# Attention pipeline of a language-model tower on one core: unpadded queries, projections two batches ahead, residual added on VectorE, ranks in six products

## Chip, core and metric

One core of a Trainium2 chip. The metric is the device time of one launch in microseconds: 424.59 us is the median of three runs of the kernel before (422.66 to 424.93). All data are 32-bit floats unless said otherwise.

## What is computed

The input is a 16x128 array of token ids, embedded into vectors of 128 numbers (that stage, `_L0_tok_ref`, isn't touched). Attention and a two-level mixture of experts follow. Cut to what matters:

```python
# x here: embedded tokens h, normalised; B, T, D, H = 16, 128, 128, 8; hd = 16
Q, K, V = (proj(W_q), proj(W_k), proj(W_v))          # heads of 16 numbers
scores = jnp.einsum('bhtd,bhsd->bhts', Q, K) / scale
attn = jax.nn.softmax(scores, axis=-1)
ctx = jnp.einsum('bhts,bhsd->bhtd', attn, V)
out = jnp.einsum('btd,ed->bte', ctx, W_o)
y = out + x                                           # the residual
y = (y - mu) * jax.lax.rsqrt(var + EPS) * ln_gamma + ln_beta
# experts: 8 groups of 8; softmax over the best 2 groups and the best 2 experts in each
h = jax.nn.relu(jnp.einsum('td,gedh->tgeh', xt, W1) + b1)
y = jnp.einsum('tgeh,gehd->tged', h, W2) + b2
```

The kernel computes only the experts picked: four per token, 8192 rows in all.

## The kernel before

Five instruction streams (TensorE, VectorE, ScalarE, GpSimd, SyncE, called PE, DVE, ACT, POOL and SP below) run side by side, each in the order written in the file, and wait for each other by semaphores (`s(name)`). There is no planner: the order of the work is that of the function `batch(b)` that each stream has.

The stages are: embedding (to about 36 us), attention with routing, batch by batch (to about 202), POOL's dispatches of the routed rows to DRAM (to 222), 128 expert tiles of 128 rows each in a loop (to 401), and the sum of the four results of each token (to 423).

A batch is one sequence of 128 tokens; two batches are a pair, whose projections are made together. The loop `for b in range(LATEST)` calls `batch(b)` for 22 values of b, 16 of them with attention. `batch(b)` works on three sequences at once: the scores of b+1, the context of b, and the output projection of b-1. Its steps, with the lines:

- `scores_for_max` (L594 to L602, PE): the scores of batch b+1, eight products with 32 rows each, one per head, into the four banks `scores`. The weights are queries, the moving data keys. Queries and keys of a head of 16 numbers stand in bands of 32 rows, the other 16 zero (`w_qk`, padded).
- `maxima` (L1230, two operations, DVE): the negated maximum of each row, for softmax.
- `max_turned` (L604, PE) transposes these into bank `turned` (`OB`), `max_copy` (ACT, L846) copies them out.
- `scores_turned` (L610 to L620, PE) makes the scores once more, transposed, and subtracts the maximum by a product with `pick_max`.
- `exps` (L848, two activations of 128x512, ACT).
- `context` (L622, PE), `context_copy` (ACT), `context_back` (L634, PE), `normed_context` (L1238, DVE), `context_out` (L640, PE), `cxT_copy` (ACT).
- `out_proj` (L646 to L650, PE): two products into `turned`: the context by `W_O`, and the identity by `xa`, which adds the residual. `residual_copy` (L873, ACT) copies the sum to `y`, and `residual_stats` (L1249, DVE) takes its statistics.
- the projections of a pair, all by way of the bank `projected` (`PB`): `pair_turned` (transposes of `xa`), `pair_queries` and `pair_keys` (two products of 256 columns each), `pair_values`, and an ACT copy behind each (L825 to L842). Even batches make queries and keys of the next pair, odd ones its values and the transposes of the pair after it. `xa`, the normalised input, comes from `normed_in` (L864, ACT) into a ring of 6.

Sequences are routed in four groups of four. `stage(b, off)` says which group is due: in batch 4(c+1)+off group c is at step off. Step 0: statistics of y (`attention_variances`) and `attention_normed` on ACT; step 1: `hidden` (L1281, DVE) and `hidden_normed` (four activations of 128x512, ACT); step 2: `router_rows`, `router_logits` (PE) and `first_picks` (DVE); step 3: `second_picks` (DVE); step 4: `router_ranks` (L669 to L683, PE), then `first_rows` and `placing` on DVE (L1335 to L1372), after which POOL's `dispatch` (L487) sends the group's rows with 16 indirect DMAs. `first_guess` is ACT's part of the standard deviation and stands ahead of `exps`. POOL's `add_beta` (L461) adds a vector to `h` once `xa` of four sequences has been made; it stands in POOL's queue ahead of `dispatch`.

`router_ranks` gives each picked (token, expert) its row: for each of five blocks of 64 columns it adds `base` (identity product, 32-bit), `ones` by `picked` of all earlier sequences of the group, and `earlier` by `picked` of its own (16-bit).

## Time and profile before

| | kernel before |
|---|---|
| median of three runs | 424.59 us (422.66 to 424.93) |
| profiled execution | 424.48 us |
| its span | 422.7 us, 9725 instructions |
| PE busy | 280.5 us, 66% |
| DVE busy | 261.1 us, 62% |
| ACT busy | 169.4 us, 40% |
| POOL busy | 221.2 us, 52% |
| mean granted clock of TensorE | 0.835 |

One execution was recorded. Its span runs from the first to the last instruction; the profiled execution's own time has 1.8 us more, around it. A row of the timeline gives the start, the length, engine and line of an instruction, or of several in a row with their count, and in brackets how long the engine was idle before it and what ended that. 32-bit matmuls show as two passes each, so x16 stands for eight products. The granted clock is given as a share of 2.4 GHz; 0.50 is the lower of its two levels, 1.2 GHz.

### The profile page before, as it was taken

What the parts mean: (1) busy time and instruction counts of PE and PEld (TensorE: products, weight loads), DVE (VectorE), ACT (ScalarE), POOL (GpSimd) and SP (SyncE); (2) the same over time, 40 slices, a digit from 0 to 9 for tenths busy, and PEclk for the clock granted to TensorE, in tenths of its full rate; (3) what the DMA queues carried; (4) which work ended last, traced back from release to release, by engine and by line L of the source; (5) the groups of instructions that cost most, each with busy time, mean ns of one, the idle gap of its engine ahead of it and who ended that gap; (6) DMA issues with size and microseconds to landing.
All of it is one profiled execution on the core that took longest, in us unless ns stands there. A gap on an engine that the chain in (4) does not pass through costs nothing.

```text
span 422.7 us, 9725 instructions
## 1 busy us (share of the span) xinstructions
PE 280.5 (66%) x2658; PEld 241.8 (57%) x2659; DVE 261.1 (62%) x881; ACT 169.4 (40%) x472; POOL 221.2 (52%) x271
## 2 busy tenths in 40 slices
PE   2264788878868866333000998898989989898700
PEld 1162566656647654323000988798989879787500
DVE  3999743455855866636400777687878767675237
ACT  2002255765475572230001555465556545453100
POOL 8211000100177477478673477777777777777700
PEclk9995599979989978555555899999999999999555
DMA  3899940000011011011367755553333333321077
GB/s 52 204 350 350 352 148 2 2 2 2 2 54 52 3 51 53 7 58 38 93 158 228 193 134 128 122 146 96 89 86 82 94 85 92 71 53 23 0 262 235
DMA packets 57977, 44.88 MB, mean 106 GB/s; under 512 B 9100, under 2 KB 53736, under 8 KB 57944
## 3 DMA queue, kind: packets, MB, share of 16 engines
q1 hardware_dynamic: 46168, 31.97, 27.7%
q0 software_dynamic: 6144, 8.56, 6.7%
q10 hardware_dynamic: 5632, 3.95, 3.1%
q8 instruction: 16, 0.26, 0.3%
q14 instruction: 17, 0.14, 0.1%
HBM read 30.46 MB, written 18.16 MB: 115 GB/s over the span
## 4 chain that ended last, share of the span: by engine, by line
PE 37%; DVE 20%; issue 11%; SPq 10%; DMA 8%; POOL 6%; ACT 6%; POOLq 1%; DVEq 0%; ACTq 0%
PE scores L747 4%; PE routed L757 4%; SPq L353 4%; PE context L757 4%; POOL dispatched_rows L492 3%; SPq L347 3%; DMA expert_outputs<-stage_area 3%; POOL expert_outputs L517 3%; PE scores L600 3%; DVE stage_area L1234 3%; DMA stage_area<-dispatched_rows 3%; DVE h L1495 2%; PE scores L740 2%; PE projected L572 2%; PE turned L747 2%
## 5 line engine op out<-in xcount | busy, mean ns | idle before, releaser
L517 POOL DMA_INDIRECT expert_outputs<-stage_area x128 | 126.0, 984 | 50.2 <-issue 26.8
L492 POOL DMA_INDIRECT dispatched_rows<-experts,pick_row x64 | 63.2, 987 | 40.1 <-DVE experts L1371 21.9
L1014 ACT ACTIVATE stage_area<-scores,stage_area 128x128 f32<-128x128 f32 x128 | 47.0, 368 | 67.8 <-PE scores L747 66.9
L740 PE MATMUL scores<-ident,stage_area 128*128 128x128 f32 x128 | 37.1, 290 | 37.7 <-DMA stage_area<-dispatched_rows 30.9
L1450 DVE COPY stage_area<-scores 128x128 f32<-128x128 f32 x128 | 36.1, 282 | 36.5 <-PE scores L740 36.3
L1007 ACT COPY stage_area<-experts 128x258 f32 x128 | 50.8, 398 | 8.6 <-DVE stage_area L1454 7.5
L747 PE MATMUL scores<-stage_area 128*128 128x128 f32 x256 | 53.9, 292 | 0.0
L464 POOL TENSOR_TENSOR h<-h,bet_a 128x512 f32<-128x512 f32 x4 | 5.6, 1405 | 73.2 <-ACT stage_area L870 73.2
L740 PEld LDWEIGHTS scores<-ident,stage_area 128*128 128x128 f32 x128 | 18.3, 143 | 43.4 <-issue 32.9
L747 PEld LDWEIGHTS scores<-stage_area 128*128 128x128 f32 x256 | 40.6, 198 | 1.0
L757 PE MATMUL routed<-experts,stage_area 128*128 x256 | 39.7, 278 | 0.5 <-ACT stage_area L1014 0.2
L757 PE MATMUL context<-experts,stage_area 128*128 x256 | 39.1, 275 | 0.0
L757 PEld LDWEIGHTS routed<-experts,stage_area 128*128 128x128 f32 x256 | 34.0, 193 | 1.1 <-issue 1.1
L757 PEld LDWEIGHTS context<-experts,stage_area 128*128 128x128 f32 x256 | 33.6, 191 | 0.2 <-issue 0.2
L1234 DVE TENSOR_REDUCE stage_area<-scores 128x4 f32<-128x512 f32 x32 | 20.6, 684 | 20.1 <-PE scores L600 19.9
L1461 DVE TENSOR_SCALAR stage_area<-routed,stage_area 128x128 f32<-128x128 f32 x64 | 22.4, 351 | 11.2 <-PE routed L757 9.9
L1461 DVE TENSOR_SCALAR stage_area<-context,stage_area 128x128 f32<-128x128 f32 x64 | 22.4, 351 | 10.4 <-PE context L757 9.3
L747 PE MATMUL turned<-stage_area 128*128 128x128 f32 x128 | 26.0, 285 | 0.0
L1454 DVE TENSOR_SCALAR stage_area<-turned,stage_area 128x128 f32<-128x128 f32 x64 | 22.4, 351 | 5.6 <-PE turned L747 4.5
L747 PE MATMUL projected<-stage_area 128*128 128x128 f32 x128 | 25.8, 284 | 0.0
L1454 DVE TENSOR_SCALAR stage_area<-projected,stage_area 128x128 f32<-128x128 f32 x64 | 22.4, 350 | 3.8 <-PE projected L747 3.0
L600 PE MATMUL scores<-stage_area 32*128 32x128 f32 x256 | 14.2, 345 | 12.2 <-ACT stage_area L835 6.7
(226 smaller groups left out, 569.9 us busy)
## 6 DMA issues: line engine op xcount, KB each, us to landing
experts<-in_L_ffn_W_dram SPq DMA_DIRECT2D x12, 1024.0 KB, 11.8
stage_area<-dispatched_rows SPq DMA_DIRECT2D x128, 66.0 KB, 1.9
experts<-expert_outputs SPq DMA_DIRECT2D x4, 1024.0 KB, 9.0
dispatched_rows<-pad_rows SPq DMA_DIRECT2D x57, 66.0 KB
experts<-in_L_ffn_W_dram ACTq DMA_DIRECT2D x2, 1024.0 KB, 7.9
expert_outputs<-stage_area POOLq DMA_INDIRECT x128, 2.2
experts<-in_L_ffn_W_dram SPq DMA_DIRECT2D x2, 896.0 KB, 11.8
dispatched_rows<-experts,pick_row POOLq DMA_INDIRECT x64, 2.3
```

The source lines that it names most:

```text
L492: nc.gpsimd.indirect_dma_start(x_rows, bass.IndirectOffsetOnAxis(ap=pick_row[:, c % 2, q, j:j + 1], axis=0), payload[:, c % 2, q, j, :], N ...
L517: nc.gpsimd.indirect_dma_start(y_rows, bass.IndirectOffsetOnAxis(ap=x_t[:, r, D:D + 1].bitcast(U32), axis=0), y_t[:, r, :], None, bounds_c ...
L600: ins = nc.tensor.matmul(scores[:, i, 128 * g:128 * g + 128], head(qT, b, i, g), head(kT, b, i, g), start=True, stop=True)
L740: nc.tensor.transpose(x_bank[r % 2][:, 0:128], x_t[:, r, 0:D], ident[:]).then_inc(s("xT_t_ps"), 1)
L747: nc.tensor.matmul(h_bank[k][r % 2][:, 0:128], w1[:, k, :], xT_t[:, r % 2, :], start=True, stop=True).then_inc(s(f"h_ps{k}"), 1)
L757: ins = nc.tensor.matmul(y_bank[r % 2][:, 0:128], hT_t[:, r % 2, k, :], w2[:, k, :], start=(k == 0), stop=(k == FC - 1))
L1007: nc.scalar.copy(w_now[:, r % W_BUFS, :], experts[:, bass.ds(e, 1), 0:FF + FC].squeeze(1)).then_inc(s("w1_now"), 1)
L1014: nc.scalar.activation(hT_t[:, r % 2, 0, :], h_bank[0][r % 2][:, 0:128], ACT.Relu, bias=w_now[:, r % W_BUFS, FF:FF + 1]).then_inc(s("hT0"), 1)
L1234: V.tensor_reduce(neg_max[:, b % 2, 64 * half:64 * half + 64].rearrange("p (i u) -> p i u", u=32)[:, :, 0:HB], scores[:, 2 * half:2 * half ...
L1450: V.tensor_copy(xT_t[:, r % 2, :], x_bank[r % 2][:, 0:128]).then_inc(s("xT_t"), 1)
L1454: V.tensor_scalar(hT_t[:, r % 2, 1, :], h_bank[1][r % 2][:, 0:128], w_now[:, r % W_BUFS, FF + 1:FF + 2], 0.0, ALU.add, ALU.max).then_inc(s ...
L1461: V.tensor_scalar(y_t[:, r, :], y_bank[r % 2][:, 0:128], x_t[:, r, D + 1:D + 2], None, ALU.mult).then_inc(s(f"y_tile{r % 2}"), 1)
```

## The change

Queries are no longer padded: `w_q` is 128x128, with the two heads of a band side by side, one product of 256 columns makes them, and `qT` has half the size. Keys keep their padding, with the zeros where the other head of the band stands (`w_k`). With that, `scores_for_max` has four products of 256 columns for eight of 128.

Projections are made by tables (`turned_at`, `keys_at`, `values_at`): pair 1's queries and keys before batch 0, its values in batch 0; pair 2's queries, keys and values in batch 2; of a later pair q the transposes in batch 2q-4, queries and keys in 2q-3, values in 2q-2. The ring of `xa` has 8 places, and batch 1 has four `normed_in`. Each product into the bank `projected` waits for the last reader of that bank (`projected_free`).

`out_proj` comes after `context`, writes to `projected`, columns 256 to 384, and has one product; `residual` on DVE adds `xa` to it, after both maxima. `residual_copy` is gone, and so is `max_turned`'s wait for `y`.

`router_ranks` has six products for nineteen: `base` to all five blocks at once, `earlier` to four, and `ones` by each sequence to all blocks behind it.

```diff
-    XA_RING = 6
+    XA_RING = 8
...
+        PAIRS = B // 2
+        turned_at = {1: -1, 2: 1, **{q: 2 * q - 4 for q in range(3, PAIRS)}}
+        keys_at = {1: -1, 2: 2, **{q: 2 * q - 3 for q in range(3, PAIRS)}}
+        values_at = {q: 2 * q - 2 for q in range(1, PAIRS)}
...
+            def projected_free(name, n):
+
+                if last_read[0] is not None:
+                    pe.wait_ge(s(last_read[0][0]), last_read[0][1])
+                last_read[0] = (name, n)
+
             def pair_turned(q):
                 pe.wait_ge(s("xa"), 2 * q + 2)
-
-                ge(pe, "v_heads", q)
+                projected_free("xaT", q + 1)
...
             def pair_queries(q):
                 pe.wait_ge(s("xaT"), q + 1)
+                projected_free("qT", q + 1)
+                nc.tensor.matmul(PB[:, 0:256], w_q[:], xaT[:, :], start=True, stop=True).then_inc(s("qT_ps"), 1)
+
+            def pair_keys(q):
+                projected_free("kT", q + 1)
                 for g in range(HB):
-                    ins = nc.tensor.matmul(PB[:, 256 * g:256 * g + 256], w_qk[:, 0, g, :], xaT[:, :], start=True,
-                                           stop=True)
-                ins.then_inc(s("qT_ps"), 1)
-
-            def pair_keys(q):
-                pe.wait_ge(s("qT"), q + 1)
-                for g in range(HB):
-                    ins = nc.tensor.matmul(PB[:, 256 * g:256 * g + 256], w_qk[:, 1, g, :], xaT[:, :], start=True,
+                    ins = nc.tensor.matmul(PB[:, 256 * g:256 * g + 256], w_k[:, g, :], xaT[:, :], start=True,
                                            stop=True)
                 ins.then_inc(s("kT_ps"), 1)
...
             def scores_for_max(b):
...
-                for g in range(HB):
-                    for i in range(HQ):
-                        ins = nc.tensor.matmul(scores[:, i, 128 * g:128 * g + 128], head(qT, b, i, g),
-                                               head(kT, b, i, g), start=True, stop=True)
+                for i in range(HQ):
+                    ins = nc.tensor.matmul(scores[:, i, 0:256], queries_of(b, i), keys_of(b, i), start=True, stop=True)
                 ins.then_inc(s("scores"), 1)
...
             def max_turned(b):
                 pe.wait_ge(s("neg_max"), 2 * b + 2)
 
-                ge(pe, "y", b - 1)
...
             def out_proj(b):
                 pe.wait_ge(s("cxT"), b + 1)
-                nc.tensor.matmul(OB[:, 256:384], cxT[:], w_T[:, W_O, :], start=True, stop=False)
-                nc.tensor.matmul(OB[:, 256:384], ident[:], xa[:, b % XA_RING, :], start=False, stop=True
+                projected_free("y", b + 1)
+                nc.tensor.matmul(PB[:, 256:384], cxT[:], w_T[:, W_O, :], start=True, stop=True
                                  ).then_inc(s("o_ps"), 1)
...
-                for q in range(ROUTED[c] + 1):
-                    o = RB[:, NE * q:NE * (q + 1)]
-                    nc.tensor.matmul(o, ident[:], base[:], start=True, stop=False)
-                    for q2 in range(q):
-                        ins = nc.tensor.matmul(o, ones[:], picked[:, q2, :], start=False,
-                                               stop=(q == ROUTED[c] and q2 == q - 1))
-                    if q < ROUTED[c]:
-                        nc.tensor.matmul(o, earlier[:], picked[:, q, :], start=False, stop=True)
+                m = ROUTED[c]
+
+                def columns(lo):
+                    return RB[:, NE * lo:NE * (m + 1)]
+                nc.tensor.matmul(columns(0), ident[:], base[:].unsqueeze(1).broadcast_to([P, m + 1, NE]), start=True,
+                                 stop=False)
+                nc.tensor.matmul(RB[:, 0:NE * m], earlier[:], picked[:, 0:m, :].rearrange("p q e -> p (q e)"), start=False,
+                                 stop=False)
+                for q in range(m):
+                    ins = nc.tensor.matmul(columns(q + 1), ones[:],
+                                           picked[:, q, :].unsqueeze(1).broadcast_to([P, m - q, NE]), start=False,
+                                           stop=(q == m - 1))
                 ins.then_inc(s("rank_ps"), 1)
...
             def batch(b):
                 more = b + 1 < B
                 if more:
                     scores_for_max(b + 1)
+                if b < B:
+                    context(b)
                 if 0 < b <= B:
                     out_proj(b - 1)
-                if b < B:
-                    context(b)
                 for c in stage(b, 4):
                     router_ranks(c)
                 if more:
                     max_turned(b + 1)
+                for q in due(keys_at, b):
+                    pair_queries(q)
+                if b != 2:
+                    for q in due(values_at, b):
+                        pair_values(q)
                 for c in stage(b, 2):
                     router_rows(c)
...
                 for c in stage(b, 2):
                     router_logits(c)
-                if b % 2 == 0 and b + 2 < B:
-                    pair_keys(b // 2 + 1)
-                if b % 2 == 1 and b + 3 < B:
-                    pair_turned(b // 2 + 2)
+                for q in due(keys_at, b):
+                    pair_keys(q)
                 if b < B:
                     context_out(b)
+                if b == 2:
+                    for q in due(values_at, b):
+                        pair_values(q)
+                for q in due(turned_at, b):
+                    pair_turned(q)
...
             max_turned(0)
+            pair_turned(1)
             pe.wait_ge(s("max_set"), 1 + H)
             scores_turned(0)
-            pair_turned(1)
+            pair_queries(1)
+            pair_keys(1)
...
-                if b % 2 == 1 and b + 3 < B:
-                    normed_in(b + 3)
-                    normed_in(b + 4)
+                if b % 2 == 1:
+                    for k in range(4 if b == 1 else b + 5, min(b + 7, B)):
+                        normed_in(k)
...
+            def residual(b):
+                c = max(k for k in range(RC) if FROM[k] <= b)
+
+                ge(dve, "h1_here", c - 1)
+                dve.wait_ge(s("o_ps"), b + 1)
+                V.tensor_tensor(y[:, c % 2, b - FROM[c], :], PB[:, 256:384], xa[:, b % XA_RING, :], ALU.add
+                                ).then_inc(s("y"), 1)
...
                 if 0 < b <= B:
+                    residual(b - 1)
                     residual_stats(b - 1)
```

ACT's `batch` has the copies in the same places as PE has the products, without `residual_copy`.

## Rows read from the trace of the kernel before

**Rows 1.** Chain that ended last, in order of time: start us, us, what.
```profile
64.76 1.30 DVE stage_area L1234 x2
...
70.09 0.50 ACT stage_area L835
70.63 0.77 PE scores L600 x16
71.42 1.30 DVE stage_area L1234 x2
...
76.94 1.30 DVE stage_area L1234 x2
...
90.25 1.24 PE scores L600 x16
```

**Rows 2.** Timeline of 57 to 83 us: start us, us, engine, line, operation, out<-in.
```profile
66.27 1.03 PE L572 MATMUL projected<-stage_area,w_qk 128*128 128x256 f32 x4
...
67.44 0.50 PE L614 MATMUL scores<-stage_area 32*128 32x128 f32 x8
...
68.68 1.09 ACT L850 ACTIVATE stage_area<-scores 128x512 f32<-128x512 f32 x2 [0.77 <-PE scores L617]
...
73.69 0.50 PE L614 MATMUL scores<-stage_area 32*128 32x128 f32 x8
```

**Rows 3.** Groups by line and form, 55 to 195 us: busy us, mean ns.
```profile
L1244 DVE TENSOR_TENSOR stage_area<-context,stage_area 128x128 f32<-128x128 f32 x16 | 4.7, 291 | 0.6
...
L878 ACT COPY y<-turned 128x128 f32<-128x128 f32 x16 | 4.1, 259 | 9.1 <-PE turned L649 9.0
...
L1300 DVE TENSOR_TENSOR rt_b<-rt_a,descending 128x288 bf16<-128x288 bf16 x8 | 3.4, 425 | 0.3
```

**Rows 4.** Timeline of 30 to 59 us.
```profile
40.59 2.08 PE L579 MATMUL projected<-stage_area,w_qk 128*128 128x256 f32 x4 [0.68 <-ACT stage_area L831]
...
49.24 1.09 ACT L850 ACTIVATE stage_area<-scores 128x512 f32<-128x512 f32 x2 [2.29 <-PE scores L617]
...
51.77 1.29 DVE L1234 TENSOR_REDUCE stage_area<-scores 128x4 f32<-128x512 f32 x2
...
55.60 0.29 DVE L1244 TENSOR_TENSOR stage_area<-context,stage_area 128x128 f32<-128x128 f32 x1
...
58.73 0.17 DVE L1184 SCALAR_TENSOR_TENSOR xa_shift<-xa_mean,xa_rstd 128x12 f32<-128x12 f32 x1
```

**Rows 5.** Stretches: length, busy us of each engine, granted clock, DMA share, GB/s.
```profile
50.00:52.00 2.00, 1.53 (x24) 1.32 (x28) 1.95 (x10) 0.59 (x2) 0.00 (x0) 0.50 1.10 350
...
90.00:92.00 2.00, 1.84 (x19) 1.56 (x19) 0.46 (x1) 1.98 (x6) 0.00 (x0) 0.50 0.04 8
```

**Rows 6.** Timeline of 82 to 116 us.
```profile
83.61 1.29 DVE L1234 TENSOR_REDUCE stage_area<-scores 128x4 f32<-128x512 f32 x2 [2.21 <-PE scores L600]
...
85.02 0.68 DVE L1284 TENSOR_TENSOR y<-y,gam_a 128x512 f32<-128x512 f32 x1
...
98.81 0.46 DVE L1298 TENSOR_REDUCE top<-routed 128x36 f32<-128x288 f32 x1 [1.69 <-PE routed L665]
...
101.61 1.29 DVE L1234 TENSOR_REDUCE stage_area<-scores 128x4 f32<-128x512 f32 x2
...
104.99 1.50 POOL L464 TENSOR_TENSOR h<-h,bet_a 128x512 f32<-128x512 f32 x1 [28.92 <-ACT stage_area L870]
...
105.40 1.25 DVE L1300 TENSOR_TENSOR rt_b<-rt_a,descending 128x288 bf16<-128x288 bf16 x1
```

**Rows 7.** Timeline of 116 to 150 us.
```profile
117.78 0.29 DVE L1252 BATCH_NORM_STATS2 stats<-y 128x6 f32<-128x128 f32 x1 [0.67 <-ACT y L878]
```

**Rows 8.** Timeline of PE, 148 to 202 us.
```profile
170.19 0.66 PE L677 MATMUL routed<-base,ident 128*128 128x64 f32 x2 [3.02 <-issue]
...
173.10 0.42 PE L679 MATMUL routed<-picked,ones 128*128 128x64 bf16 x4
```

**Rows 9.** Timeline of POOL, 100 to 235 us.
```profile
202.23 1.01 POOL L492 DMA_INDIRECT dispatched_rows<-experts,pick_row  x1 [1.75 <-DVE experts L1371]
```

73 lines of the change are left out of this document (40 added, 33 removed).

## Prediction

> **What bounds the kernel now.** I read four views, in this order. The chain that ended last, in order of time [rows 1], shows that from 43 to 166 us the work is one serial loop over the 16 batches: `scores_for_max` on PE, `maxima` on DVE, `max_turned`, a copy, `scores_turned`, `exps` on ACT, the next scores. A tail that routes the last group follows, then POOL's dispatches up to 222 us, then the expert tiles. The change touches only what lies before the last dispatch, and every expert tile waits for the dispatched rows, so its gain or loss there is handed on in full. I count one thing: when the last group's dispatch starts (202.23 us, [rows 9]), by way of the starts of `maxima`.
>
> [rows 1] show what alternates: maxima start at 64.76, 71.42 and 76.94 us, so a batch that makes queries and keys takes 6.66 us and one that makes values 5.52. In the first, the scores (70.63) wait for the keys' copy that ends at 70.59, not for `exps`. The timeline [rows 2] gives the inside: with values, `scores_turned` starts 73.69-71.42=2.27 us after the maxima start, with queries 67.44-64.76=2.68; `exps` start 1.24 later (68.68-67.44) and last 1.09. With 0.15 to the scores and 71.42-70.63=0.79 to the maxima, 2.27+1.24+1.09+0.15+0.79=5.54, the measured 5.52. An ordinary batch is a chain of latencies; no engine is full. In the routing batches DVE is: in the timeline [rows 6] the picks begin at 98.81, run without a gap, and only then do the next maxima start (101.61). Last come the stretches with their granted clock [rows 5].
>
> **The steady batches.** Keys are made one batch before they are due, so their copy gates no more. One query product of 256 columns replaces two, which took 1.03 [rows 2] for four passes: 0.43 of stream stays. New on the path is the bank: queries and values are written to the `projected` bank, from which DVE now reads the residual, queued behind both maxima (1.30 [rows 1]). No row shows this operation; the nearest are DVE's 128x128 multiply out of PSUM at 291 ns and the ACT copy that it replaces at 259 ns [rows 3]. I take 0.29, same engine and shape. A product then starts 1.30+0.05+0.29+0.06=1.70 after the maxima start (now 66.27-64.76=1.51), streams 0.43, and `context_back` takes 0.31, the rest of the way from 66.27 to 67.44 (1.17-0.86): `scores_turned` at 2.44. Batches of both kinds take 2.44+1.24+1.09+0.15+0.79=5.71. Four wide products for eight in `scores_for_max` give between 0 (the same columns stream) and 0.2 (the rest of the 0.77 of [rows 1]); I take 0.06, as the columns decide: 5.65. The bounds of the bank wait are 0 and 0.35.
>
> A DVE operation out of PSUM costs 32 ns more than the ACT copy [rows 3]. The Trainium skill, "VectorE: DVE Perf Modes", Specifications, says that VectorE sits closer to SBUF and ScalarE closer to PSUM, which speaks against this move; its section on the TRN2 errata gives 120+FD cycles at 0.96 GHz, an estimate of 258 ns for this add. With 258 the interval would be 0.03 us shorter. The row decides.
>
> **The start: late by 2.5 us.** Queries and keys of pair 1 now stand in PE's queue before the second scores. The clock there is granted at 0.50, 1.2 GHz [rows 5]. Exps end at 49.24+1.09=50.33 [rows 4], 0.2 later with the added transposes; the queries' copy (0.4) follows on ACT, and the keys' products, which wait for it since both use one bank, take 2.08 [rows 4]. The second maxima start not at 51.77 but 0.2+0.4+2.08 less today's slack of 0.15 later: 54.3. Behind them on DVE come the normalised context and the moments of twelve sequences, 58.90-55.60=3.3 us [rows 4]: 54.3+1.3+1.4 (until the context is back)+3.3=60.3; today the next maxima start 0.34 after 58.90: late 1.05. In batch 1 ACT has four `normed_in` ahead of exps instead of two: 0.25 more. In batch 2 keys still gate, and the values and transposes of pair 3 stand behind them: the keys' copy ends 5.6 after the maxima start, then values 0.65, their copy 0.37, transposes 0.4, scores 0.79: 7.85 instead of 6.66. Late 2.5. No DMA is moved, and SP's queue isn't touched; POOL's memset of the weights gets smaller in a place that hides it.
>
> **Batches 3 to 7.** Batches 3 and 4 take 2x5.65 instead of 5.52+6.67 (83.61-76.94): 0.9 back, less 0.05 for copies. In batch 5, `hidden` starts 1.41 after the maxima (85.02-83.61, [rows 6]), and exps wait for its moments; with the residual and its statistics between, 1.30+0.29+0.29=1.88: +0.47. Late 2.1.
> In batch 6 PE is at 0.50 [rows 5] and full: the second `out_proj` product (0.6 at this clock) and a queries' product of twice 1.03 go, values (0.9) and some of ACT's longer queue come: I take 0.85 off until the picks start, whose 2.8 us on DVE follow. Late 1.25. In batch 7 one DVE operation takes 1.25 us (105.40) where its group's mean is 0.425 [rows 3, 6]; it lies inside POOL's `add_beta` (104.99 for 1.50). That has its input two odd batches earlier now, near 88 us, where DVE has operations of 0.16: 0.85 back, 0.2 lost to the residual. Late 0.6.
> The Trainium skill, "GPSIMD Engine Reference", Specifications, says that the two engines share SBUF interfaces and contend when a DVE instruction has two SBUF inputs; by that rule, the trace agrees, since the slow one has two.
>
> **Batches 8 to 15.** 8 and 12 are DVE's (first rows, placing), and stay: the ranks lie beside the maxima. In 9 and 13 the statistics of y waited for an ACT copy behind four normalisations (117.78, idle 0.67, [rows 7]); less what else is due, -0.25 each. Batch 10 is like 6 but mostly at full clock: -0.35. Batch 14 has no projections, only the shorter `out_proj` at the lower clock: -0.5. In 15 DVE goes from first to second picks with the residual between: +0.3. That makes 0.6-0.25-0.35-0.25-0.5+0.3=-0.45.
>
> **The ranks.** Nineteen products become six. At the lower clock the old ones take 173.52-170.19=3.33 us [rows 8]. The new ones stream 320 columns in two f32 passes; four passes of 256 took 2.08 with their tail [rows 4], 0.46 each without, so 1.15. Then 256+256+192+128+64=896 bf16 columns: four products of 64 span 0.42 [rows 8], half of it tail by my estimate, 0.055 each, 0.77 for 14 times 64. With 0.25 to the read, 2.2. I take 1.1 off for each of the last two groups, where they lie in the open: 2.2. Bounds 0.6 (weight loads exposed at each product) and 1.4. In the first two groups the maxima cover them.
>
> **The sum.** 2.5-0.85+0.47-0.85-0.65-0.25-0.35-0.25-0.5+0.3-2.2=-2.6 us. POOL has 1.75 us idle before the last dispatch [rows 9]; its dispatch of group 2 moves with that group (-1.55), so only the last 1.1 must fit into 1.75. The profiled execution takes 424.48 us (span 422.7 and 1.8 around it), the median of the runs shown 0.1 more: 421.9.
>
> **Rivals.**
> (1) The start costs less and the steady batches gain more. For it: the added products lengthen PE's unbroken work, so the clock could rise before the keys (1.03 for 2.08), and wide scores could give 0.2 in each of five batches; against it, PE still waits for ACT in between. 1.0+0.7, and 0.7 if batches 10 and 14 stay at full clock: 419.5.
> (2) The bank takes the place of the keys' copy. Products, residual and `out_proj` share one bank, so PE's product stands behind DVE's queue, and where PE is slow `out_proj` is late, hence the residual, hence the values. Batches 3, 4, 6 and 10 then gain nothing (0.85+0.85+0.35): 424.0. For it: the residual ends 0.13 after today's product starts. Against it: the wait is 0.35 at most.
> (3) Slower: PE stays at 1.2 GHz in batches that now run at 2.4. The change takes work off PE (an `out_proj` product, half the queries) and leaves its waits. Scores took 1.24 at the lower clock and 0.77 at the higher [rows 1]; with 0.9 for `scores_turned` in proportion and 0.2 for the turned maxima, 1.6 us a batch. It decides once three of the batches 1 to 5 run so: about 5 us, 427. For it: at 90 us the clock is at 0.50 [rows 5] though PE had worked since 43. Against it: in an ordinary batch no gap grows.
> The Trainium skill, "TensorE: Matmul & The Clock Gate", What's actually happening, has it that the default state is throttled and that activity releases it; rival 3 is what less activity would do.
> (4) The change doesn't do what it says: keys could still gate. In batch 2 they do, and that is in the sum; later the copy is a whole batch ahead.
>
> **How the numbers follow.** Forecast 0.46 (its own band 420.3 to 423.6, by the bounds of ranks, bank wait and scores), rival 1 0.22, rival 2 0.20, rival 3 0.12. The range takes in rivals 1 and 2 with part of their own bands, 418.3 to 425.5, and leaves out rival 3 and the ends. About 0.5% (2.1 us, below 422.4) is what a measurement of this kernel can tell from no change. Faster: rival 1 and three quarters of the forecast, 0.57; slower: rival 3 and a little more, 0.13; same: the rest, 0.30.
>
> **What would show it.** Maxima of batch 1 at 54.3 and the fifth at 74; from there intervals of 5.65 with no wait for the keys' copy; `hidden` at 1.9 after its maxima; POOL's third `add_beta` near 90; 2.2 us of rank products; the last group's dispatch from 199.6. Wrong would be a clock of 0.50 between 60 and 80 us, products that wait for the residual by over 0.35, or a last dispatch bound by POOL.

## The result and the profile after

The changed kernel took 419.05 us (median of 4) beside 423.62 for the kernel before. The ratio is 0.9862, 95% interval 0.9824 to 0.9899: a gain of 5.8 us. The ratios here, and medians said to be of "the ratio's runs", leave out executions that fell in a slower state (one of the four here, 428.05 us). The forecast was 421.9, a gain of 2.6. Sign and range held, but the gain is more than double the forecast's, and the interval leaves the forecast out. Its profiled execution took 418.39 us, with a span of 416.6.

The time is followed as in the prediction, by the starts of `maxima` (M0 is batch 0's) and then the dispatch starts. "Change" compares the first profiles of the two kernels; "again" compares second profiles of both, taken later (r17 less r16 below). A difference of one execution from one other is not a mean: where the two columns disagree, neither is the kernel's. In brackets is the batch as the prediction counts it.

| stretch | before | after | change | again | forecast |
|---|---|---|---|---|---|
| start to M0 | 44.83 | 43.32 | -1.51 | -1.62 | 0 |
| M0 to M6 (start; 3, 4) | 38.78 | 39.85 | +1.07 | +1.40 | +1.65 |
| M6 to M7 (5) | 7.93 | 7.73 | -0.20 | +0.32 | +0.47 |
| M7 to M8 (6) | 10.07 | 9.09 | -0.98 | -0.37 | -0.85 |
| M8 to M9 (7) | 6.85 | 7.21 | +0.36 | +0.42 | -0.65 |
| M9 to M10 (8) | 7.37 | 6.77 | -0.60 | -0.59 | 0 |
| M10 to M11 (9) | 8.67 | 7.81 | -0.86 | -0.36 | -0.25 |
| M11 to M12 (10) | 9.06 | 8.35 | -0.71 | -3.07 | -0.35 |
| M12 to M13 (11) | 6.73 | 7.97 | +1.24 | +1.29 | 0 |
| M13 to M14 (12) | 7.30 | 6.75 | -0.55 | -0.56 | 0 |
| M14 to M15 (13) | 7.93 | 7.57 | -0.36 | +0.16 | -0.25 |
| M15 to group 2's dispatch | 21.33 | 18.48 | -2.85 | -0.38 | -1.3 |
| to the last group's dispatch | 25.38 | 24.34 | -1.04 | -1.00 | -1.1 |
| last dispatch, sum | 202.23 | 195.24 | -6.99 | -4.36 | -2.6 |

After the last dispatch 0.9 us is given back (220.47 to 221.36); the second profiles don't show it (221.13 to 220.79). Below is the chain that ended last of the changed kernel, in order of time (start us, us, what); it answers [rows 1] and the start in [rows 4].

```profile
49.29 2.07 PE projected L594 x4
51.36 1.21 PE scores L618 x8
52.60 1.30 DVE stage_area L1263 x2
...
67.44 1.06 PE projected L594 x4
68.65 0.27 ACT stage_area L894
68.92 0.49 ACT stage_area L867
69.45 0.73 PE projected L601 x4
70.20 0.38 ACT stage_area L873
70.72 0.41 PE projected L583 x2
71.13 0.69 PE scores L618 x8
71.84 1.30 DVE stage_area L1263 x2
...
78.88 0.33 PE turned L624
79.20 0.58 PE projected L601 x4
```

The start went as worked out: pair 1's keys at 1.2 GHz stand in front of the second scores, and M1 is 9.28 after M0 instead of 6.94 (+2.34, forecast +2.5). Between M3 and M4 keys still gate, then values, their copy and transposes follow: 8.02 (forecast 7.85). In the steady pairs, M4 at 71.84 to M6 at 83.17, no keys' copy stands on the chain, and the intervals are 5.69 and 5.64 (forecast 5.65). In the groups by line and form the residual is cheaper than its stand-in of [rows 3], the multiply, at 291 ns:

```profile
L1283 DVE TENSOR_TENSOR y<-projected,stage_area 128x128 f32<-128x128 f32 x16 | 4.5, 281 | 0.6 <-PE projected L665 0.5
```

The timeline of the changed kernel (start us, us, engine, line, operation, out<-in) answers [rows 6], [rows 8] and [rows 9]. The ranks of group 2 last 2.15 us (forecast 2.2, before 3.3), and `hidden` (L1321) starts 1.73 after its maxima (forecast 1.88):

```profile
84.90 0.67 DVE L1321 TENSOR_TENSOR y<-y,gam_a 128x512 f32<-128x512 f32 x1
...
89.10 1.26 POOL L474 TENSOR_TENSOR h<-h,bet_a 128x512 f32<-128x512 f32 x1 [25.82 <-ACT stage_area L902]
...
133.88 0.65 POOL L487 TENSOR_TENSOR combine<-one_hot,pair_vals 128x256 f32<-128x256 bf16 x1
133.97 1.67 DVE L1336 TENSOR_TENSOR rt_a<-rest,top 128x288 bf16<-128x288 f32 x1
...
165.42 1.40 PE L695 MATMUL routed<-base,ident 128*128 128x320 f32 x2 [2.12 <-issue]
166.62 0.42 PE L697 MATMUL routed<-picked,earlier 128*128 128x256 bf16 x1
166.83 0.74 PE L700 MATMUL routed<-picked,ones 128*128 128x256 bf16 x4
```

The third `add_beta` came at 89.10, as forecast, but DVE's overlap with POOL did not end: `combine_weights` meets a pick at 133.97 (1.67 us for an operation of 0.46). In the kernel before it met the same pick at 136.85 (0.97), so 0.7 of M12 to M13's +1.24 is this operation; without any overlap the interval is 7.09 (r6 below), still 0.36 over before's 6.73. The clock in the start and in the sixth batch, in the stretches (columns as in [rows 5]):

```profile
50.00:52.00 2.00, 2.00 (x12) 1.06 (x10) 0.21 (x2) 0.59 (x1) 0.00 (x0) 0.50 1.09 348
66.00:68.00 2.00, 2.00 (x38) 1.66 (x37) 0.50 (x2) 0.86 (x2) 0.00 (x0) 1.00 0.00 0
90.00:92.00 2.00, 1.87 (x26) 1.22 (x26) 1.10 (x2) 2.00 (x5) 0.37 (x1) 0.80 0.00 0
```

### The profile page after: what moved, and what is told of

It reads as the page before. It is cut to its first block, busy times and chain, and to the rows that moved or that the text cites. A ratio compares the mean times of both kernels' runs of the same rounds, so it can differ in the third digit from the quotient of the medians.

```text
span 416.6 us, 9247 instructions
## 1 busy us (share of the span) xinstructions
PE 278.7 (67%) x2414; PEld 230.6 (55%) x2415; DVE 263.4 (63%) x897; ACT 163.7 (39%) x457; POOL 219.7 (53%) x271
## 4 chain that ended last, share of the span: by engine, by line
PE 32%; DVE 23%; issue 13%; SPq 11%; DMA 8%; POOL 7%; ACT 5%; POOLq 0%; ACTq 0%; DVEq 0%
PE scores L773 4%; DVE stage_area L1263 4%; SPq L363 4%; PE routed L783 4%; POOL dispatched_rows L502 3%; PE context L783 3%; SPq L357 3%; POOL expert_outputs L527 3%; DMA stage_area<-dispatched_rows 3%; DMA expert_outputs<-stage_area 3%; DVE h L1533 2%; PE scores L766 2%; PE scores L618 2%; PE turned L773 2%; PE projected L773 2%
## 5 line engine op out<-in xcount | busy, mean ns | idle before, releaser
L783 PE MATMUL context<-experts,stage_area 128*128 x256 | 40.0, 280 | 0.0
L783 PEld LDWEIGHTS context<-experts,stage_area 128*128 128x128 f32 x256 | 34.5, 196 | 0.2 <-issue 0.2
L1499 DVE TENSOR_SCALAR stage_area<-routed,stage_area 128x128 f32<-128x128 f32 x64 | 22.4, 351 | 11.7 <-PE routed L783 10.0
L1499 DVE TENSOR_SCALAR stage_area<-context,stage_area 128x128 f32<-128x128 f32 x64 | 22.5, 351 | 11.2 <-PE context L783 10.1
L882 ACT ACTIVATE stage_area<-scores 128x512 f32<-128x512 f32 x32 | 17.3, 590 | 10.7 <-PE scores L633 10.7
```

Source lines behind the costliest of these rows:

```text
L783: ins = nc.tensor.matmul(y_bank[r % 2][:, 0:128], hT_t[:, r % 2, k, :], w2[:, k, :], start=(k == 0), stop=(k == FC - 1))
L882: nc.scalar.activation(probsT[:, b % 2, 2 * half:2 * half + 2, :, :].rearrange("p i g t -> p i (g t)"), scores[:, 2 * half:2 * half + 2, 2 ...
L1499: V.tensor_scalar(y_t[:, r, :], y_bank[r % 2][:, 0:128], x_t[:, r, D + 1:D + 2], None, ALU.mult).then_inc(s(f"y_tile{r % 2}"), 1)
```

## Experiments: the parts, alone and together

The base is the kernel before, 424.4 to 424.9 us in every set of runs. Theory at first: the ranks' part was undersized, because they also hold up the first two groups; the rival was a chance difference in the overlap of DVE and POOL. For the changed kernel, the eight of its ten runs that the ratios take have the median 417.9.

**r1, the six rank products alone.**

```diff
-for q in range(ROUTED[c] + 1):   # nineteen products of 64 columns
+matmul(columns(0), ident, base x (m + 1)); matmul(RB[:, 0:NE * m], earlier, picked[0:m])
+for q in range(m): matmul(columns(q + 1), ones, picked[q] x (m - q))
```

> The kernel before with the six rank products and nothing else of the change. Theory 1: the ranks are worth 1.1 us in each of the last two groups, and in batches 8 and 12 too, about 0.6 each, since there they hold back the turned maxima, the transposed context and so DVE; the last dispatch starts 3.3 us earlier and the time is 423.6-3.3=420.3. Theory 2 (the forecast's): maxima cover them in batches 8 and 12, 2.2 us in all, 421.4.

Measured 420.47 (0.9926, 0.9887 to 0.9965): 4.0 us by the medians, 3.1 by the ratio. The time alone does not tell theory 1 (3.3) from theory 2 (2.2); the intervals below do.

**r2, all but the ranks.** The changed kernel with the old `router_ranks`.

> The changed kernel with the nineteen rank products of before. Theory 1: 3.3 us over the changed kernel's 418.4, 421.7. Theory 2: 2.2 over it, 420.6. If the rest of the change gains only through where POOL's combine weights happen to fall beside the picks, the picks of batch 15 are slow again and it comes to the 423.6 of before.

Measured 423.62 (0.9985, 0.9955 to 1.0016): the rest of the change is worth 0.6 us in this run, and the ranks over 5, more than either theory gave them. The third possibility of the expectation is part of it. From M15 to group 2's dispatch r2 takes 21.76 where the changed kernel takes 18.48, and the timeline of r2 shows a pick beside POOL's `combine_weights` (from 165.78 on) again, which lasts 0.20 in the changed kernel:

```profile
165.49 1.77 DVE L1354 TENSOR_TENSOR pair_vals<-top 128x36 f32<-128x36 f32 x1
```

Another 1.9 us lie in M11 to M12 (10.28, granted clock 0.72, where the changed kernel has 8.35 at 1.00). So r2 can't be read as the price of the ranks alone. Up to the last dispatch, from group 2's, it takes 25.37 against 24.34. And the ranks cost in the first groups too: M9 to M10 was 7.42 in r2 and 6.77 in the changed kernel, 6.85 in r1 where before has 7.37. For M13 to M14 the four are 6.92, 6.75, 6.83 and 7.30: there r2 takes back only 0.17 of 0.55. The timeline of before, where the old ranks of group 0 end and the turned maxima follow them on PE:

```profile
110.22 0.28 PE L679 MATMUL routed<-picked,ones 128*128 128x64 bf16 x4
110.34 0.31 PE L608 MATMUL turned<-ident,stage_area 128*128 128x128 f32 x1
...
111.77 0.21 DVE L1242 RECIPROCAL stage_area<-context 128x8 f32<-128x8 f32 x1 [0.81 <-PE context L637]
```

and that of r1, with the same batch:

```profile
107.99 0.33 PE L608 MATMUL turned<-ident,stage_area 128*128 128x128 f32 x1
...
109.44 0.21 DVE L1246 RECIPROCAL stage_area<-context 128x8 f32<-128x8 f32 x1 [0.29 <-PE context L637]
```

The turned maxima start 1.88 after the maxima (108.46) in before and 1.33 (106.66) in r1, and DVE's wait for the context falls from 0.81 to 0.29: 0.52, the whole difference of the interval.

**r3, unpadded queries and wide scores alone, in the old order.**

```diff
+matmul(PB[:, 0:256], w_q, xaT)
+for i in range(HQ): matmul(scores[:, i, 0:256], queries_of(b, i), keys_of(b, i))
```

> The kernel before with unpadded queries (one product of 256 columns, a copy of 256, four wide score products) and the old order. Theory 1: the first maxima start at 43.3 instead of 44.8 (a query product and half a copy less at the lower clock, 1.0, and POOL's shorter memset 0.5), and in batches 0, 2 and 4 the keys gate 0.4 earlier each: the last dispatch is 2 to 2.7 us earlier, 421.2. Theory 2: only the start counts, 1.5 us, as the later batches are DVE's, 422.1.

Measured 421.9 (0.9936, 0.9898 to 0.9973), between the two theories. M0 is at 43.24, so the whole earlier M0 comes from this part. In this profile it is lost again by M2 (59.14, before 59.24): pair 1's keys in batch 0 take 2.08 us at the lower clock, where before has 1.13, and M1 to M2 is 8.97 for 7.47 (r13 and r18 show the same, 8.96 and 8.77). M9 to M10 and M13 to M14 fall to 6.94 and 6.88, since a shorter query product stands in front of `context_back`. The chain of r3 shows an interval of 6.22 with keys (before 6.66), with the copy of the keys still on it:

```profile
68.08 1.06 PE projected L577 x4
69.14 0.12 PE turned L644
69.26 0.02 issue
69.28 0.27 ACT stage_area L868
69.55 0.50 ACT stage_area L841
70.05 0.04 issue
70.09 0.76 PE scores L601 x8
```

**r9, r10: the order alone, the residual alone.** r9 is r3 with the new order of the projections; r10 is the kernel before with one `out_proj` product into the turned bank and DVE's add from there.

```diff
-matmul(OB[:, 256:384], ident, xa[b])        # r10; and ACT's residual_copy
+V.tensor_tensor(y, OB[:, 256:384], xa[b], ALU.add)
```

> The changed kernel with the residual and the ranks of the kernel before: it keeps the unpadded queries, the wide scores and the new order of the projections. Beside the run with unpadded queries alone (421.9 us) it shows what the order alone is worth. Theory 1, the parts add up: all but the ranks gave 423.6, and the residual back in the turned bank cost 2.1 on top of the changed kernel, so 421.9+1.7+2.1=425.7, that is, the order alone loses nearly 4 us (2.3 at the start between the first and the second maxima, and the interval in which keys still gate), and the move of the residual pays part of it back. Theory 2, the parts do not add up, as the loss is the start (2.3 of it) less 0.25 to 0.3 in each of five steady batches, and the residual's price was a matter of the last batches: 421.9+2.3-1.4=422.8. Both expect steady intervals of 5.5 us from the fifth maxima on and 9.3 between the first two.

> The kernel before with one part alone: out_proj is one product, and DVE adds the residual out of the turned bank (bank wait of projections unchanged). Theory 1: the residual's move takes a second PE product and an ACT copy off full batches, as when it was undone in the changed kernel (2.1 us): 422.4 us, with the intervals of batches 6 and 10 shorter by 0.5 each. Theory 2: it only helps the new order, where PE's projections and the copies stand in another place; in the old order DVE's added operation of about 0.25 us lies on the way in the routing batches and is given back there: 424.3.

Measured 425.81 (0.9995, 0.9955 to 1.0035) and 424.84 (0.9997, 0.9962 to 1.0033). The new order without its residual costs 3.9 us beside r3 by the medians, 2.5 by the ratios. It loses 1.6 between M3 and M4 (7.83 against 6.22) and gains 0.7 between M5 and M6 (5.51 against 6.23), but this is not where the loss is: at M6 r9's profile is 1.7 ahead of r3's (80.94 against 82.61), because in r9 the clock had risen before pair 1's keys (see r6). The loss lies behind: 1.7 in M7 to M8 (11.45 against 9.79, clock 0.70 against 0.77), 0.9 each in M9 to M10 and M13 to M14 at full clock, 0.5 in M14 to M15, and 1.9 from M15 to group 2's dispatch, where its picks lie beside POOL's `combine_weights` (0.98 us for an operation of 0.30 at 169.05).

The residual alone gains nothing. Its profile trades stretches: M11 to M12 is 8.79 (r16 below has 11.41), and M9 to M10 is 10.40 instead of 7.37, at a clock of 0.67 instead of 1.00.

**r4, the changed kernel with the old residual.**

> The changed kernel with the residual as before: two products into the bank of the transposes, an ACT copy, no wait of the projections for DVE. Theory 1: the bank wait costs 0.15 us in each of the five batches whose scores are gated by exps, but the old way costs 0.25 in batches 9 and 13 and 0.5 in batches 6 and 14: 0.5 to 1 us more than the changed kernel, 419.2. Theory 2: the wait for the bank is the price of the change, and without it the kernel is 1.5 us faster, 416.9.

Measured 421.11 (0.9908, 0.9871 to 0.9945): the residual on DVE is worth 2 to 3 us in the new order, more than theory 1 gave it. M7 to M8 was 11.39 instead of 9.09, but at a granted clock of 0.70 instead of 0.81, so this interval is in part the clock's; four batches later both kernels are at 1.00, with 9.29 and 8.35.

**r13, r18: queries and ranks together, old order, old residual; r17: the changed kernel again. r15: the old order with all the rest.** In r15 the residual is read from the turned bank, as in r10.

> The kernel before with the two parts that gained alone, the unpadded queries (421.9 us) and the six rank products (420.5), and with its own order of the projections and its own residual. Theory 1, the parts add up and the new order with the residual's move gives nothing: 421.9-4.2=417.7, at or below the changed kernel's 419.05. Theory 2, both parts alone gained from the same thing (they end DVE's and POOL's overlap in the last groups, which can end only once), so together they gain less than their sum: 419.6 or more, and the new order is what carries the changed kernel below that.

> The changed kernel with the order of the projections of the kernel before (and the residual's bank and place of product that go with it): unpadded queries, six rank products, the residual on DVE out of the turned bank. Theory 1, the residual's move gains nothing in the old order, as when it was made alone (424.84 beside 424.86), and only repairs what the new order costs: 417.7, as without it. Theory 2, the order costs its 3.9 us (421.9 to 425.8) in every company and the residual's 2.1 stay: 415.3.

> The changed kernel, unchanged, for a second profile and more runs (its first median rests on four), on the same chip as r18. Theory 1, new order and residual together are worth nothing: it agrees with r18 within 0.7 us, both near 419.2, and its intervals repeat (9.3 between the first two maxima, 5.6 to 5.7 from the fifth on, 8.0 where keys gate, 8.1 to 8.5 in the twelfth). Theory 2, four runs and six were too few and the new order is worth about 1.5 us: 418.4 here and 420 there.

> The kernel before with unpadded queries and six rank products again, beside the changed kernel on the same chip. Theory 1: within 0.7 us of it, near 419.2. Theory 2: 1.5 us above it.

r13 took 419.25 (0.9874, 0.9839 to 0.991), r18 420.83 (0.9816, 0.9734 to 0.9898); the changed kernel took 417.91 in r17 (0.9832, 0.9788 to 0.9876). Of the ratio's runs, eight each, the medians are 418.9 for queries and ranks alone and 417.9 for the changed kernel. The ratios of the two kernels average the same (0.9845 and 0.9847), and the last dispatch starts at 196.01 and 195.58 in r13 and r18, at 195.24 and 195.41 in the changed kernel. Single runs of r18 spread from 414.1 to 422.9, so what the new order and the residual are worth together stays between nothing and some 3 us (an estimate from this spread), and nothing is the likelier. Against the 424.5 of before, queries and ranks alone bring 5.6 of the changed kernel's 6.6 us by the medians, and all of it by the ratios. r15 took 421.33 (0.9916, 0.9883 to 0.9948): not the 417.7 of theory 1, nor the 415.3 of theory 2. Its timeline shows one reason:

```profile
64.32 0.30 PE L608 MATMUL turned<-ident,stage_area 128*128 128x128 f32 x1 [0.70 <-DVE y L1254]
...
70.80 0.30 PE L608 MATMUL turned<-ident,stage_area 128*128 128x128 f32 x1 [0.71 <-DVE y L1254]
```

In the turned bank the add stands in front of `max_turned`, on the serial loop. Intervals that are 5.51 and 6.23 in r13 are 5.77 and 6.48 in r15 (one more, M5 to M6, took 8.07 at a clock of 0.79), and in r10 5.79 and 6.92 where before has 5.52 and 6.67: 0.25 a batch, one add. In the projected bank the same add stands in front of a projection and costs less: 5.69 and 5.64 with it, 5.51 and 5.51 without (r4), so 0.18 and 0.13. Residual and new order need each other: with queries and ranks in place, each without the other loses (r4, r15).

## Experiments: phase, clock and start

**r5, r6: `combine_weights` of all groups behind the last dispatch**, in the kernel before and in the changed one.

```diff
-if c < RC - 1: combine_weights(c)     # after dispatch c
-combine_weights(RC - 1)
+for c in range(RC): combine_weights(c)   # after the last dispatch
```

> The kernel before with POOL's combine weights of all four groups behind the last dispatch. Theory 1: in the picks of batches 7, 11 and 15 DVE's operations with two SBUF inputs are slowed by POOL's; without the combine weights batch 15's picks lose their 1.3 us of slow operations and batch 11's 0.8, and the last dispatch starts 2 us earlier: 421.6. Theory 2: the slow operations are not POOL's doing: no change, 423.6.

> The changed kernel with the combine weights behind the last dispatch. Theory 1: it has one slow operation in batch 11 (1.67 for 0.46) and a short one (0.74 for 0.43), none in batch 15's second picks but that one: 1.5 us off, 416.9, and the difference to the kernel before with the same edit is 4.7, not 5.9, as 1.3 of the gain was the picks of batch 15 falling clear of POOL. Theory 2: no change, 418.4.

r5 took 424.36 (1.001, 0.9968 to 1.0051), r6 417.75 (0.9837, 0.9794 to 0.9881). In r5 the stretch from M15 to group 2's dispatch fell from 21.33 to 18.95. The first profile of before shows what was avoided, DVE's picks beside POOL:

```profile
167.88 0.80 POOL L477 TENSOR_TENSOR combine<-one_hot,pair_vals 128x256 f32<-128x256 bf16 x1
...
168.22 0.71 DVE L1321 TENSOR_TENSOR pair_vals<-top 128x36 f32<-128x36 f32 x1
168.85 0.78 DVE L1322 TENSOR_TENSOR rt_a<-one_hot 128x288 bf16<-128x288 bf16 x1
```

Yet the total did not move. So either the overlap is rare, or the time is lost elsewhere. The profile of r5 lost it elsewhere: M1 to M2 was 9.54 (before 7.47) and M7 to M8 11.61 at a clock of 0.71. But that execution took 427.5, one of five between 427.5 and 428.9, while the other seven took 422.6 to 424.7.

For the changed kernel r6 shows no gain beside 417.9: M12 to M13 fell from 7.97 to 7.09, and M10 to M11 rose from 7.81 to 8.43 at a lower clock (0.60 for 0.78). Its profile shows something else. The start is the changed kernel's, instruction for instruction, and pair 1's keys ran at full clock:

```profile
49.28 1.13 PE L593 MATMUL projected<-stage_area,w_k 128*128 128x256 f32 x4 [0.46 <-ACT stage_area L862]
```

M1 came 7.81 after M0 instead of 9.28. The same holds in r2 and r9 (keys 1.13, M1 after 7.73 and 7.65). Nine profiles here have this start; in three of them the clock had risen before the keys, in six it had not. What decides it stays open.

**r16, the kernel before again.**

> The kernel before, unchanged, for a second profile. Theory 1: its intervals from the seventh to the eighth and from the eleventh to the twelfth maxima, at 1.2 GHz or not, differ between executions (10.07 and 9.06 us in the first profile, 9.5 to 11.7 in the variants of the old order), and so does the last group's stretch before its dispatch (21.3 with DVE beside POOL's combine_weights, 18.9 without). The total stays within 422.5 to 428, as what one stretch loses another gets. Theory 2: the first profile's intervals are typical, each within 0.3 us again.

Measured 422.71, with M15 to group 2 in 18.93 and these picks:

```profile
166.78 0.20 DVE L1321 TENSOR_TENSOR pair_vals<-top 128x36 f32<-128x36 f32 x1
166.89 0.30 DVE L1322 TENSOR_TENSOR rt_a<-one_hot 128x288 bf16<-128x288 bf16 x1
```

0.20 and 0.30 instead of 0.71 and 0.78, since `combine_weights` began 1.3 us after them, at 168.51. Theory 1 holds, as far as two profiles can say. Two of the first profile's features are not in the second: the overlap (2.4 us too long; it comes back in r2, r9 and r11) and a fast M11 to M12 (9.06, here 11.41). The stretches of M11 to M12 of before, first and again, and of the changed kernel:

```profile
124.50:133.56 9.06, 8.21 (x96) 6.55 (x96) 4.73 (x12) 5.52 (x12) 6.88 (x8) 0.89 0.16 52
```

```profile
122.68:134.09 11.41, 10.06 (x95) 7.92 (x96) 4.67 (x12) 6.02 (x13) 8.67 (x10) 0.71 0.17 53
```

```profile
121.80:130.10 8.30, 6.96 (x98) 4.98 (x92) 4.85 (x12) 5.86 (x13) 6.42 (x7) 1.00 0.17 54
```

The longer it is, the lower its clock: 0.89, 0.71, 1.00. In the ten profiles of kernels of the old order it lasted 8.7 to 11.7, and over 11 in six of them; in the seven of the new order with residual and ranks as changed it lasted 8.3 to 8.6. The order alone doesn't do it: r9 has 11.39 at 0.70 and r2, which lacks only the ranks, 10.28 at 0.72. The changed kernel's two profiles repeat each other within 0.1 us in every stretch up to the last dispatch.

**r7, POOL's payload memset later.** POOL clears a tile of 4224 columns at 9 us, while DVE builds the embedding's indices.

```diff
-nc.gpsimd.memset(payload[:], 0.0)     # among the first constants
+add_beta(0); add_beta(1); nc.gpsimd.memset(payload[:], 0.0); add_beta(2)
```

> The changed kernel with POOL's memset of the payload (3.6 us at 9.3 to 13) moved behind the second add_beta near 63 us. Theory 1: a DVE operation of 96x128 that takes 3.4 us there waits for POOL's memset, on the chain; it falls to 0.3 and everything after starts 3 us earlier: 415.3. It also explains the 0.5 us by which the changed kernel's first normalisation is early: the weights' memset ahead of it is half as long. Theory 2: the operation is slow for another reason: 418.4.

Measured 414.82 (0.9754, 0.9712 to 0.9796): 3 us below the changed kernel's 417.9, 4 by the ratios (0.9754 against 0.9862 and 0.9832). Theory 1 holds. The timeline of the changed kernel, and then of r7:

```profile
9.10 3.61 POOL L455 MEMSET experts<- 128x4224 f32 x1
...
9.93 3.00 DVE L1146 TENSOR_SCALAR stage_area<-stage_area 96x128 f32<-96x128 f32 x1
```

```profile
9.68 0.22 DVE L1147 TENSOR_SCALAR stage_area<-stage_area 96x128 f32<-96x128 f32 x1
```

The same DVE operation takes 0.22 us without the memset and 3.00 beside it, and M0 is at 40.30 instead of 43.32. Of these 3.0 us only 0.7 are left at M3 in this profile: M1 to M2 is 7.19 for 5.83, since the clock stays at 0.50 up to 54 us, and M2 to M3 is 6.34 for 5.39, at a clock of 0.73 for 1.00. The memset in its new place is not what costs there: r12 below has it there too, with M2 to M3 in 5.40. The last dispatch starts 1.8 earlier than in the changed kernel. The profiled execution took 416.29, while the six go down to 413.27. In before the DVE operation takes 3.44, since the memset starts at 9.60 there and ends later. In the changed kernel POOL's queue is 0.5 ahead, which is a third of the earlier M0; 0.2 of it is the smaller memset of the weights (0.30 for 0.51), and the rest is not shown to be the change's, as r1, with the old weights' memset, has 9.25. The Trainium skill, "SBUF — State Buffer", Who interferes with whom, says that a VectorE `tensor_scalar` in a two-port mode and a GpSimd instruction hold a shared port pair exclusively, so that the later one waits for the whole of the earlier; by that rule, the trace agrees, since 9.93+3.00 lies 0.22, the operation's own time, behind 9.10+3.61. (That the operation ran in a two-port mode is not shown here.)

**r8, the start as before.** Pair 1's queries and keys in batch 0, its values in batch 1.

```diff
-keys_at = {1: -1, 2: 2, ...}
+keys_at = {1: 0, 2: 2, ...}
```

> The changed kernel with pair 1's queries and keys made in batch 0 and its values in batch 1, as before. Theory 1: the second maxima start 2 us earlier, but the third ones wait for the keys' copy again and DVE's moments: the fourth start within 0.3 us of the changed kernel's 63.8, and the time is the same, 418.4. Theory 2: the advance of pair 1 is a loss of the order of the 2.3 us by which it delays the second maxima: 416.5.

Measured 419.79 (0.9864, 0.9813 to 0.9914). M0 to M1 fell to 6.93, but M1 to M2 rose from 5.83 to 7.92 and M3 to M4 from 8.02 to 9.45, the latter at a clock of 0.82 for 1.00: in this profile the start's price is paid later, not saved. How much of that is the edit's and how much the execution's clock is not shown.

**r11, PE kept busy.** Products that nobody reads: three to five behind the keys of batches 5, 9 and 13, and twelve at the start. The expectation puts the twelve before pair 1's transposes; in the kernel they stand before pair 0's, at 28 us.

> The changed kernel with products that nobody reads (256 columns, into columns of the turned bank that no one uses at that time) where PE waits: twelve before pair 1's transposes at the start, three after the keys' products of batches 5 and 9, five after those of batch 13. They add PE work and no dependence. Theory 1, the clock is what makes the start and the batches 6 and 10 slow, and PE's activity before them sets it: the keys' products of pair 1 take 1.03 us instead of 2.08, the first interval falls from 9.3 to about 7.5 and the total to 417.0. Theory 2, the granted clock of these stretches does not follow what PE does there: the intervals stay, the added products delay their followers a little, 419.5.

Measured 418.61 (0.9833, 0.9776 to 0.9891). Its timeline shows the twelve, pair 0's query product, and pair 1's keys:

```profile
27.93 7.09 PE L573 MATMUL turned<-w_k,ident 128*128 128x256 f32 x24 [1.66 <-DVE h L1193]
37.01 0.67 PE L593 MATMUL projected<-stage_area,w_q 128*128 128x256 f32 x2 [0.56 <-ACT stage_area L866]
48.34 2.08 PE L598 MATMUL projected<-stage_area,w_k 128*128 128x256 f32 x4 [0.46 <-ACT stage_area L870]
```

The twelve did bring the clock up: it is 0.50 from 28 to 30 us and 1.00 from 32 to 38, pair 0's query product takes 0.67 instead of 1.19, and M0 is at 42.38. It did not last: 0.53 from 38 to 40 and 0.50 behind it, so pair 0's and pair 1's keys took 2.08 each. The profiled execution was the longest of the six (423.41), and in three of nine profiles these keys were fast anyway. So r11 does not test what the same products would do just before pair 1's transposes, and the total (the ratio's runs have a median of 418.0) shows no gain.

**r12, r14: both late moves together**, in the changed kernel (r12) and in r13's kernel (r14).

> The changed kernel with POOL's payload memset behind the second add_beta and all combine_weights behind the last dispatch. Each was run alone (414.8 and 417.8 us against 419.05). Theory 1, the two gains are of different places (the start, and DVE's picks beside POOL) and add up: 413.5. Theory 2, the contention of DVE with combine_weights was already nearly avoided by the changed kernel's phase, and what the late combination gained alone was only its own run's clock: 414.8, equal to the memset alone.

> The kernel before with the unpadded queries, the six rank products, POOL's payload memset behind the second add_beta and all combine_weights behind the last dispatch. The same two late moves took the changed kernel from 419.05 to 414.3. Theory 1, the old order is at least as good: 413.0. Theory 2, the new order is worth about 2 us once the parts are together: 415.5, over the changed kernel with the same moves (414.3).

Measured 414.29 (0.9723, 0.9665 to 0.978) and 414.64 (0.9772, 0.9726 to 0.9818): both some 10 us faster than the kernel before, and the best here. What the late combination adds to the memset is 0.5 by these medians and 1.3 by the ratio's runs (413.5 against 414.8), with intervals that overlap: the theories of r12 aren't told apart. The two orders again can't be told apart either.

## Why the prediction was wrong

**What held.** The loop as the bound; the start's price in the profiles of the changed kernel (+2.34 for 2.5); keys gating once more in batch 2; 5.65 in the steady batches; the ranks' 2.15 us and -1.0 in the last group; `add_beta` near 90.

**The step that failed first: "In the first two groups the maxima cover them", and "8 and 12 are DVE's [...], and stay: the ranks lie beside the maxima".** They do lie beside them. But the old ones lasted longer than the maxima, and on PE they stand ahead of `max_turned` and `context_back`, for which DVE waits 0.81. M9 to M10 and M13 to M14 fell by 0.60 and 0.55. r1 shows 0.52 and 0.47 with nothing else changed, and r2 takes back 0.65 and 0.17. The same wait holds the projections: in the old order a shorter query product alone saves 0.43 and 0.42 there (r3), with the ranks 0.93 and 0.88 (r13); the changed kernel makes values in batch 8. The cover was named and its length not compared: 1.15 us in all, 0.8 to 1.0 of it the ranks'.

**The start to M0, booked at nothing.** The prediction wrote that the memset of the weights "gets smaller in a place that hides it", and it costed pair 1's query product, not pair 0's, which is the same code. On the chain, one query product for two and a copy of 256 for 512 columns save 1.0 (from the first transposes to the keys 2.87 for 3.87), and the first normalisation starts 0.5 earlier (35.20 for 35.70), through POOL's queue and DVE's wait: 1.5 us. Both pairs of profiles have it (1.51, 1.62). r3 shows that it belongs to the queries' part, r7 what the wait is. In the changed kernel it is kept (M0 to M6 costs no more than forecast); in r3's profile it was lost again by M2.

**The new order's gain, booked at 0.85 each for batches 3 and 4, 6, and at 0.35 for 10.** The intervals came out, but part of the gain belongs to another part of the change. Beside r3, which has the unpadded queries in the old order, the steady pair falls only from 11.74 to 11.33, and at M6 the changed kernel is no further than r3 (83.17 against 82.61). Order and residual together come out between 0 and 3 us.

**Batch 7, -0.65 forecast, +0.36 measured.** The overlap with `add_beta` did go. But the projections' order puts a query product there, at 1.2 GHz: `context_back` starts 2.62 after the maxima (102.61-99.99) instead of 1.95, so the second picks start 0.9 later and eat the 0.85. The timeline of the changed kernel:

```profile
101.62 1.19 PE L589 MATMUL projected<-stage_area,w_q 128*128 128x256 f32 x2
101.80 0.27 ACT L878 COPY stage_area<-turned 128x128 f32<-128x128 f32 x1 [2.74 <-PE turned L624]
102.61 0.63 PE L653 MATMUL context<-ident,stage_area 128*128 128x128 f32 x2
```

**Overlaps of POOL and DVE, and one execution taken for the kernel.** Only `add_beta` was searched for. `combine_weights` cost the first profile of before 2.4 us at 168 us, and the changed kernel 0.9 at 134 (7.97 less r6's 7.09), where before pays some as well. The first made M15 to group 2 look 1.55 better than forecast; by the second profiles it fell by 0.38 where 1.3 was forecast, so the terms of batches 14 and 15 and the ranks of group 2 came out 0.9 too large there. What takes the 0.9 is not shown. The forecast was summed against an execution that had the overlap and had been spared 2.4 in M11 to M12. The two cancel in its total, so the median agreed with it, and no term for either was in the sum. In the changed kernel that stretch stays at 8.3 to 8.6, against 8.7 to 11.7 in the old order; the prediction held the difference for 0.35. By the second profiles this stretch alone gives 3.07 of the 4.36, the largest single term, and its clock went from 0.71 to 1.00, PE's busy time in it from 10.06 to 6.97. But kernels of the old order with queries and ranks (r13, r18) stay at 11.2 to 11.3 there and reach the last dispatch at nearly the same time, as beside the changed kernel r13 spends 1.6 less from M12 to M15, 0.7 less from there to the last dispatch and 0.5 less up to M6.

**The sum.** The start (1.6) and batches 8 and 12 (1.15) are 2.75 us, the size of the miss in the gain (3.2). By the second profiles the whole way to the last dispatch is only 1.7 more than forecast: other terms missed by as much both ways, M11 to M12 by 2.7 in its favour, M8 to M9, M12 to M13 and M15 to group 2's dispatch by 0.9 to 1.3 against it. So these two are shown as terms that were missing, not as the only cause of the distance.

**Rivals.** Rival 1's time, 419.5, is nearest to the result, but its mechanism is not in the changed kernel's two profiles: the keys of the start still take 2.07 and wide scores gained 0.02 (M less start of scores 0.77, before 0.79). Its first half, a clock that rises before the keys, did happen in three of nine profiles with this start, and was worth 1.5 us there; that the other runs of the changed kernel had it or not, no profile says. Rival 2, the bank in place of the keys' copy, costs 0.15 in steady batches. Rival 3 fell: between 60 and 80 us the clock is 1.00. Rival 4 fell beyond batch 2.

## What to carry to other kernels

Ask of every shortened or moved instruction who stands behind it on its own engine, not only what runs beside it; that is where part of the ranks' gain was. Take a second profile of the kernel before a sum is made against it: stretches that differ between two executions of one program (9.06 and 11.41 here) need a term of their own. A profile of a variant is one execution too: before a difference is put down to the edit, compare the granted clock of the stretch, and look whether another variant with the same edit shows it (M2 to M3 of r7 and r12). Look for every DVE operation that lasts several times its group's usual time, from the first microsecond on: moving one memset was worth 3 to 4 us, half or more of what the whole change brought.

## What the runs showed of the hardware

- A DVE `tensor_scalar` with one input in SBUF waited for the end of a POOL memset, which reads nothing: 0.22 us became 3.00 and 3.44. Two `tensor_tensor` on DVE beside the same memset (9.28 and 9.61 in the changed kernel) took 0.29 each, as without it in r7.
- The wait doesn't end with POOL's instruction: at 133.97 the pick lasted 1.67 us, over three POOL operations in a row (0.65, 0.26 and 0.63 from 133.88 on); in r17 the same pick took 1.72.
- Four products of 256 columns take what eight of 128 did: 0.71 against 0.73 us at full clock.
- One program's stretch was granted 0.89 in one execution and 0.71 in the next (M11 to M12 of before). In the changed kernel, with nearly the same work in another order, it was 1.00, and the length repeated within 0.3 us in seven profiles of it and its variants.
- With twelve 32-bit products of 256 columns from 27.93 us on, the granted clock was 0.50 at 28 to 30 us, 1.00 from 32 to 38 and 0.50 again at 40 (r11). Pair 1's keys at the start, with the same products just before them, took 1.13 us in three profiles and 2.07 or 2.08 in six.
